# Cross-attention and routed experts: the row scales of two batches computed together on GpSimd, and steps of VectorE, ScalarE and TensorE reordered

### What is the reference?

```python
def _layernorm(x, axis=-1, eps=1e-05):
    m = jnp.mean(x, axis=axis, keepdims=True)
    v = jnp.var(x, axis=axis, keepdims=True)
    return (x - m) / jnp.sqrt(v + eps)
...
    C_q = Q @ Wq_d
    C_kv = K @ Wkv_d
    CqWqk = (C_q @ W_qk).reshape(b, n, H, LKV)
    scores = jnp.einsum('bnhl,bkl->bhnk', CqWqk, C_kv) / jnp.sqrt(...)
    attn = jax.nn.softmax(scores, axis=-1)
    V_up = (C_kv @ Wv_u).reshape(b, nkv, H, HD)
    out = jnp.einsum('bhnk,bkhd->bnhd', attn, V_up)
...
    logits = jnp.einsum('bsd,ed->bse', x, route_w)
    topk_v, topk_idx = jax.lax.top_k(logits, 1)
    route_weight = one_hot(topk_idx[..., 0], E) * topk_v
    h = jnp.einsum('bsd,erd->bser', x, A)
    wh = route_weight[..., None] * h
    out = jnp.einsum('bser,eor->bso', wh, Bw)
...
x = x + _L0_xattn_ref(_layernorm(x), ctx, ...)
x = x + _L0_ffn_ref(_layernorm(x), route_w, A, Bw)
```

### What was edited?

- GpSimd: `scale_x` and `scale_y` become `scales(bx, by)`, at the place of `scale_y`: one instruction adds EPS to both variances (now side by side in `mv`), one raises them to the powers of the two columns of `powers` (-0.5 for x, -1.0 for y, as before). The factors of the y side move into `SD` (y is scaled before it is squared) and `WF`.
- TensorE: x's transposed scale goes into O instead of T, and stands inside the queries, behind their fifth chunk, instead of ahead of the scores. The values no longer wait for r_bc; the next outputs do.
- ScalarE: r_bc is read behind the two v_hi instead of ahead of x_hi; yT_hi of the first half comes ahead of the second p_hi.
- VectorE: the first routing step stands between the reciprocals and the products of the attention output, the last one behind the first v_lo; the second v_lo comes ahead of q_lo.
- TensorE, iteration 2 alone: `heads(1, 1)` comes ahead of the first maxima.

```diff
...
     QS = 32.0
+    SD = 1.0 / E ** 0.5
+    WF = WS / AS ** 2
     SOFT = 1.0 / (WS * L ** 0.5)
...
         ymean = sb("ymean", [P, 1], f32)
-        ysq = sb("ysq", [P, 2], f32)
         top = sb("top", [P, 4], f32)
...
         bn = sb("bn", [P, 2, 6], f32)
-        mv = sb("mv", [P, 2, 2], f32)
+        mv = sb("mv", [P, 2, 4], f32)
         bn_last = sb("bn_last", [P, 2, 6], f32)
...
         wq_mm, wqc_ready, wqhi_ready, wqlo_ready = (sem(n) for n in ("wq_mm", "wqc_ready", "wqhi_ready", "wqlo_ready"))
-        xhi_ready, xlo_ready, r_ready, r_mm, rbc_ready, qs_ready = (sem(n) for n in (
-            "xhi_ready", "xlo_ready", "r_ready", "r_mm", "rbc_ready", "qs_ready"))
+        xhi_ready, xlo_ready, scaled, r_mm, rbc_ready, qs_ready = (sem(n) for n in (
+            "xhi_ready", "xlo_ready", "scaled", "r_mm", "rbc_ready", "qs_ready"))
         xThi_in = [sem(f"xThi_in{n}") for n in range(2)]
...
         pv_mm5, om_ready, o_ready = sem("pv_mm5"), sem("om_ready"), sem("o_ready")
-        y_ready2, y_mean, y_var, y_ln, y_scale = (sem(n) for n in (
-            "y_ready2", "y_mean", "y_var", "y_ln", "y_scale"))
+        y_ready2, y_mean, y_var, guarded = (sem(n) for n in ("y_ready2", "y_mean", "y_var", "guarded"))
         yT_mm2, yThi_ready2, yTlo_ready2 = sem("yT_mm2"), sem("yThi_ready2"), sem("yTlo_ready2")
...
             return M[:, 0:P] if b < 2 else M[:, P:2 * P]
+
+        def x_scaled(b):
+
+            return b - 1
+
+        def y_scaled(b):
+
+            return b + 2
+
+        def y_square(b):
+
+            return mv[:, (b + 1) % 2, 2:3]
 
...
 
-            def scale_x(b):
-                if live(b) and b >= 2:
-                    pool.wait_ge(x_stat, b + 1)
-                    wait(pool, r_mm, b - 2)
-                    part, stat = ln[:, 0, :], mv[:, b % 2, :]
-                    nc.gpsimd.tensor_scalar(part[:, 1:2], stat[:, 1:2], 1.0, EPS, ALU.mult, ALU.add).then_inc(x_ln, 1)
-                    pool.wait_ge(x_ln, 6 + b - 1)
-                    nc.gpsimd.tensor_tensor(part[:, 2:3], part[:, 1:2], powers[:, 0:1], ALU.pow).then_inc(r_ready, 1)
+            def scales(bx, by):
+                of_x = live(bx) and bx >= 2
+                if not of_x and not live(by):
+                    return
+                cols = slice(0 if of_x else 1, 2 if live(by) else 1)
+                base, result = ln[:, 1, 0:2][:, cols], ln[:, 1, 2:4][:, cols]
+                if of_x:
+                    pool.wait_ge(x_stat, bx + 1)
+                    wait(pool, r_mm, bx - 2)
+                    count, slot = x_scaled(bx), bx % 2
+                if live(by):
+                    wait(pool, wh_ready, by)
+                    count, slot = y_scaled(by), (by + 1) % 2
+                if by < NB - 1:
+                    if live(by):
+                        pool.wait_ge(y_var, by + 1)
+                    nc.gpsimd.tensor_scalar(base, mv[:, slot, 1:3][:, cols], 1.0, EPS, ALU.mult,
+                                            ALU.add).then_inc(guarded, 1)
+                else:
+                    pool.wait_ge(last_stat, 1)
+                    nc.gpsimd.tensor_scalar(base, mv_last[:, 1:2], 1.0, EPS, ALU.mult,
+                                            ALU.add).then_inc(guarded, 1)
+                pool.wait_ge(guarded, count)
+                nc.gpsimd.tensor_tensor(result, base, powers[:, cols], ALU.pow).then_inc(scaled, 1)
 
...
 
-            def scale_y(b):
-                if not live(b):
-                    return
-                wait(pool, wh_ready, b)
-                part = ln[:, 1, :]
-                if b < NB - 1:
-                    pool.wait_ge(y_var, b + 1)
-                    nc.gpsimd.tensor_scalar(part[:, 1:2], ysq[:, b % 2:b % 2 + 1], AS * AS / E, AS * AS * EPS,
-                                            ALU.mult, ALU.add).then_inc(y_ln, 1)
-                else:
-                    pool.wait_ge(last_stat, 1)
-                    nc.gpsimd.tensor_scalar(part[:, 1:2], mv_last[:, 1:2], AS * AS, AS * AS * EPS,
-                                            ALU.mult, ALU.add).then_inc(y_ln, 1)
-                pool.wait_ge(y_ln, b + 1)
-                nc.gpsimd.tensor_tensor(part[:, 2:3], part[:, 1:2], powers[:, 1:2], ALU.pow).then_inc(y_scale, 1)
-
             def c_low(b):
...
             def iteration(i):
-                scale_y(i - 5)
+                scales(i - 2, i - 5)
                 residual(i - 4, 0)
...
                     expert_weights_low()
-                scale_x(i - 1)
                 p_low(i - 3, 2)
...
 
-            scale_y(NB - 3)
+            scales(NB, NB - 3)
             residual(NB - 2, 0)
             residual(NB - 2, 1)
-            scale_y(NB - 2)
+            scales(NB, NB - 2)
             add_y(NB - 3, 0)
             add_y(NB - 3, 1)
-            scale_y(NB - 1)
+            scales(NB, NB - 1)
             add_y(NB - 2, 0)
...
                     wait(dve, xn_ready, min(b - 1, 2))
-                    wait(dve, r_ready, b - 3)
+                    wait(dve, scaled, x_scaled(b - 2))
                     for k in range(2):
...
                     dve.wait_ge(x_bn2, 2 * b + 2)
-                    nc.vector.bn_aggr(mv[:, b % 2, :], bn[:]).then_inc(x_stat, 1)
+                    nc.vector.bn_aggr(mv[:, b % 2, 0:2], bn[:]).then_inc(x_stat, 1)
 
...
 
-            def attention_output(b):
+            def attention_output(b, between=None):
                 if not live(b):
...
                 nc.vector.reciprocal(re, oe[:, :, :, HD]).then_inc(o_step2, 1)
+                if between is not None:
+                    route_top(between)
                 dve.wait_ge(o_step2, 2 * b + 2)
...
 
+            def logits(b):
+                return proj_bank(b)[:, ER:HR]
+
+            def tie(b):
+                return proj_bank(b)[:, 2 * P:2 * P + NX]
+
+            def route_top(b):
+                if live(b):
+                    dve.wait_ge(h_mm, b + 1)
+                    wait(dve, y_mean, min(b + 1, NB - 1))
+                    nc.vector.tensor_reduce(top[:, 0:1], logits(b), AX.X, ALU.max).then_inc(route4, 1)
+
+            def route_tie(b):
+                if live(b):
+                    dve.wait_ge(route4, 4 * b + 1)
+                    nc.vector.scalar_tensor_tensor(tie(b), logits(b), top[:, 0:1], prefer[:], ALU.is_equal,
+                                                   ALU.mult).then_inc(route4, 1)
+
+            def route_first(b):
+                if live(b):
+                    dve.wait_ge(route4, 4 * b + 2)
+                    nc.vector.tensor_reduce(top[:, 1:2], tie(b), AX.X, ALU.max).then_inc(route4, 1)
+
+            def route_weight(b):
+                if live(b):
+                    dve.wait_ge(route4, 4 * b + 3)
+                    nc.vector.tensor_scalar(rw[:], tie(b), top[:, 1:2], top[:, 0:1], ALU.is_equal,
+                                            ALU.mult).then_inc(route4, 1)
+
             def route(b):
-                if not live(b):
-                    return
-                dve.wait_ge(h_mm, b + 1)
-                wait(dve, y_mean, min(b + 1, NB - 1))
-                logits, tie = proj_bank(b)[:, ER:HR], proj_bank(b)[:, 2 * P:2 * P + NX]
-                nc.vector.tensor_reduce(top[:, 0:1], logits, AX.X, ALU.max).then_inc(route4, 1)
-                dve.wait_ge(route4, 4 * b + 1)
-                nc.vector.scalar_tensor_tensor(tie, logits, top[:, 0:1], prefer[:], ALU.is_equal,
-                                               ALU.mult).then_inc(route4, 1)
-                dve.wait_ge(route4, 4 * b + 2)
-                nc.vector.tensor_reduce(top[:, 1:2], tie, AX.X, ALU.max).then_inc(route4, 1)
-                dve.wait_ge(route4, 4 * b + 3)
-                nc.vector.tensor_scalar(rw[:], tie, top[:, 1:2], top[:, 0:1], ALU.is_equal,
-                                        ALU.mult).then_inc(route4, 1)
+                route_top(b)
+                route_tie(b)
+                route_first(b)
+                route_weight(b)
 
...
                 dve.wait_ge(route4, 4 * b + 4)
-                dve.wait_ge(y_scale, b + 1)
+                dve.wait_ge(scaled, y_scaled(b))
                 wait(dve, wT_mm, b)
-                nc.vector.scalar_tensor_tensor(wh[:], proj_bank(b)[:, 0:ER].rearrange("p (e r) -> p e r", e=NX), ln[:, 1, 2:3],
+                nc.vector.scalar_tensor_tensor(wh[:], proj_bank(b)[:, 0:ER].rearrange("p (e r) -> p e r", e=NX), ln[:, 1, 3:4],
                                                rw[:].unsqueeze(2).broadcast_to([P, NX, R]), ALU.mult,
...
                     wait(dve, f_mm2, 2 * b)
-                    nc.vector.scalar_tensor_tensor(w_lo[:], S[:, 0:P], WS, w_hi[:], ALU.mult,
+                    nc.vector.scalar_tensor_tensor(w_lo[:], S[:, 0:P], WF, w_hi[:], ALU.mult,
                                                    ALU.subtract).then_inc(wlo_ready, 1)
...
                 result(i - 5, 1)
-                attention_output(i - 3)
-                route(i - 4)
```

(40 more changed lines are left out.)

### Where does the old version spend its time?

One profiled execution on the slowest core, in us unless ns is written; L12 is line 12 of the kernel. 1 busy time (PEld: TensorE's weight loads), 2 busy tenths in 40 slices (PEclk: granted clock), 3 DMA queues, 4 the chain that ended last, 5 costly groups with the idle time before them and its releaser, 6 DMA issues.

```text
span 250.9 us, 9225 instructions
## 1 busy us (share of the span) xinstructions
PE 232.4 (93%) x3458; PEld 177.7 (71%) x3458; DVE 209.5 (84%) x430; ACT 194.9 (78%) x414; POOL 206.7 (82%) x219
## 2 busy tenths in 40 slices
PE   7798969889999999999999999999999999998873
PEld 7685856658686777768686878686777768685641
DVE  2395867858989898989899998989898989979984
ACT  2758968779797979797988979797979796877561
POOL 6456889998899999999999999999999999664062
PEclk9999999979999999999999999999999999999999
DMA  7999365996995969896988989889959696202005
GB/s 242 334 270 223 154 125 132 159 272 201 170 249 128 231 155 222 179 185 222 208 213 151 248 179 228 170 212 163 246 141 213 105 180 57 88 4 86 3 36 215
DMA packets 71931, 43.88 MB, mean 175 GB/s; under 512 B 63176, under 2 KB 65224, under 8 KB 71888
## 3 DMA queue, kind: packets, MB, share of 16 engines
q1 hardware_dynamic: 71888, 43.30, 76.8%
HBM read 19.69 MB, written 8.39 MB: 112 GB/s over the span
## 4 chain that ended last, share of the span: by engine, by line
PE 73%; ACT 9%; DVE 6%; issue 5%; POOL 5%; POOLq 0%; DVEq 0%; ACTq 0%
PE T L1224 6%; PE D L1137 4%; PE D L1175 4%; PE S L1240 3%; PE T L1160 3%; PE T L1120 3%; DVE v_lo L549 3%; ACT v_hi L845 3%; PE S L1242 3%; PE S L1241 3%; PE T L1161 3%; PE D L1184 3%; PE T L1122 3%; PE D L1179 2%; PE T L1121 2%
## 5 line engine op out<-in xcount | busy, mean ns | idle before, releaser
L438 POOL TENSOR_TENSOR p_lo<-prob,p_hi 128x512 f16<-128x512 f32 x60 | 68.3, 1160 | 4.6 <-ACT p_hi L864 4.3
L559 DVE TENSOR_REDUCE nmax<-D 128x8 f32<-128x1024 f32 x32 | 39.2, 1224 | 1.4 <-PE D L1137 0.4
L858 ACT ACTIVATE prob<-D 128x512 f32<-128x512 f32 x64 | 38.1, 601 | 1.8 <-PE D L1184 1.8
L445 POOL TENSOR_TENSOR y_sb<-x_sb,o_sb 128x512 f32<-128x512 f32 x30 | 37.8, 1285 | 2.0 <-DVE o_sb L599 0.3
L864 ACT ACTIVATE p_hi<-prob 128x512 f16<-128x512 f32 x64 | 39.4, 647 | 0.0
L431 POOL TENSOR_TENSOR c_lo<-c_sb,c_hi 128x1024 f16<-128x1024 f32 x15 | 32.0, 2136 | 0.0
L403 POOL TENSOR_TENSOR x_lo<-x_sb,x_hi 128x1024 f16<-128x1024 f32 x14 | 30.0, 2143 | 1.3 <-ACT x_hi L799 1.3
L549 DVE TENSOR_TENSOR v_lo<-T,v_hi 128x512 f16<-128x512 f32 x32 | 21.9, 688 | 6.8 <-ACT v_hi L845 6.7
L1211 PE MATMUL O<-v_hi,p_hi 128*128 128x65 f16 x224 | 26.1, 195 | 1.5 <-POOL p_lo L438 0.9
L1212 PE MATMUL O<-v_lo,p_hi 128*128 128x65 f16 x224 | 26.1, 193 | 0.0
L837 ACT ACTIVATE g_hi<-T 128x512 f16<-128x512 f32 x32 | 19.2, 601 | 8.8 <-PE T L1122 8.8
(11 more groups left out here) (189 smaller groups left out, 851.0 us busy)
## 6 DMA issues: line engine op xcount, KB each, us to landing
x_sb<-in_x_dram SPq DMA_DIRECT2D x16, 512.0 KB, 3.9
c_sb<-in_ctx_dram SPq DMA_DIRECT2D x16, 512.0 KB, 4.7
out_dram<-o_out SPq DMA_DIRECT2D x15, 512.0 KB, 2.9
y_sb<-in_L_xattn_Wq_d_dram SPq DMA_DIRECT2D x1, 512.0 KB, 5.7
wqk_f<-in_L_xattn_W_qk_dram SPq DMA_DIRECT2D x1, 512.0 KB, 7.5
wv_f<-in_L_xattn_Wv_u_dram SPq DMA_DIRECT2D x2, 256.0 KB, 8.7
o_sb<-in_L_ffn_A_dram SPq DMA_DIRECT2D x1, 512.0 KB
y_sb<-in_L_ffn_Bw_dram SPq DMA_DIRECT2D x1, 512.0 KB, 11.6
```

The costliest lines, as they stand in the source:

```text
L438: nc.gpsimd.tensor_tensor(p_lo[:, g, :], prob[:, g, :], p_hi[:, g, :], ALU.subtract).then_inc(plo_ready4, 1)
L445: nc.gpsimd.tensor_tensor(y_sb[:, b % RING, half(k)], x_sb[:, b % RING, half(k)], o_sb[:, b % 2, half(k)], ALU.add).then_inc(y_ready2, 1)
L559: nc.vector.tensor_reduce(nmax[:, :, G4 * j:G4 * j + G4], D[:].rearrange("p z (h t) -> p z h t", t=P), AX.X, ALU.max, negate=True).then_in ...
L858: nc.scalar.activation(prob[:, g, :], D[:, g % 2, :], ACT.Exp, scale=SOFT).then_inc(prob_ready4, 1)
```

### What were the times without the change?

| | |
|---|---|
| time, median of 3 runs | 252.61 us (251.71 to 252.75) |
| the profiled execution | 252.66 us, span 250.9 us |
| granted TensorE clock, mean | 0.992 of full speed |
| PE busy | 232.4 us, 93% |
| VectorE (DVE) busy | 209.5 us, 84% |
| GpSimd (POOL) busy | 206.7 us, 82% |
| ScalarE (ACT) busy | 194.9 us, 78% |
| chain that ended last | PE 73%, ACT 9%, DVE 6%, issue 5%, POOL 5% |

### What did the forecast say?

TensorE was taken to set the pace, with small holes left by other engines; 14 batches of 0.15 to 0.2 us, less some 0.2 us, gave about 2.3 us off 252.6: 250.3 us, range 247.6 to 253.0.

### What happened to the run time?

New time over old: 0.9939, so faster.

The changed kernel takes 250.7 us in the median of 20 runs (249.44 to 253.16); the kernel before, run beside it, takes 252.38 us (251.55 to 253.16). The ratio is 0.9939, with a 95% interval of 0.9924 to 0.9954. By that ratio it is 1.54 us less (1.16 to 1.92); between the two medians it is 1.68 us.

The account below looks back on a forecast made before the run.

Parts of the forecast that it names:

- The value of the place: ScalarE: r_bc moves from ahead of x_hi to behind v_hi, so v_lo and TensorE start 0.15 us sooner a batch.
- GpSimd's pair of 0.19 and 0.55 us less a batch: GpSimd: one scale pair fewer a batch only lengthens its 0.33 us wait for ScalarE's squares; worth nearly nothing.
- VectorE's new order and the earlier yT_hi: VectorE: second v_lo fills the 0.51 us wait for q_hi; later work moves forward, so the round follows, keeping the gain.
- The sum: Whole kernel: 0.15 to 0.2 us in 14 batches, 2.1 to 2.8 us, less some 0.2: about 2.3 off 252.6.
- VectorE's first routing step ahead of the attention output: VectorE: top's reduce ahead of o_sb, with the unshortened start and end, costs some 0.2 us in all.
- The rival: Transposed scale amid TensorE's queries: ScalarE waits before the second exp, losing 0.2 us in 14 batches; 255.4 us; slower 0.10.

### Why was the prediction right, and where it was not?

**The cause of the outcome.** ScalarE's row from the turned maxima (nmaxT) to v_hi runs without a hole, then VectorE makes v_lo, and only then may TensorE transpose y into the bank that the values held. TensorE sat idle 0.18 us for v_lo in each of eleven rounds. r_bc, ScalarE's copy of x's transposed scale, stood in this row and moved out of it, and the idle time fell to 0.04 us. With only r_bc and the transpose that feeds it moved in the kernel before, it took 250.71 us against 252.43 us (ratio 0.9928, 0.9904 to 0.9952), and a round went from 13.45 to 13.28 us; with everything else made and this left out, it took 252.58 us and a round 13.45 us. A spare copy of the same size put into the row ahead of x_hi, in the changed kernel, brought the round back to 13.47 to 13.48 us; behind v_hi it left the round at 13.28 to 13.29 us. So TensorE's new bank and its new place for the transpose do not give the gain without ScalarE's new place. No kernel has ScalarE's new place with TensorE's old one, so TensorE's own share is not measured by itself; its row gives 0.03 us of the 0.17, the transpose taking 0.11 us of the chain in place of 0.14.

**Step by step.**

- *The value of the place, 0.15 to 0.2 us a batch, read from the distance between the start of r_bc and the next start on ScalarE (0.15 us):* right. The round became 0.17 us shorter, v_hi 0.16 us earlier in it. The record of r_bc is 0.27 us long; taking that for its price would have given over one and a half times the gain. In part it was luck that the whole step counted: the prediction did not ask how long TensorE's own queries last, and they end only 0.04 us before the transposes of y now. The Trainium skill, "Perfetto Trace Analysis", section "Optimizing Scalar/DVE Operations", gives each ScalarE instruction a data-access overhead of about 51 ns of engine time on PSUM and 93 ns on SBUF, and says that the profiled latency is about twice that, since the write-acknowledgement half overlaps with the next instruction. The traces agree in direction and order: steps of 0.15 to 0.18 us for r_bc from PSUM, 0.20 us for the spare copy from SBUF, both with records near 0.3 us.
- *GpSimd's pair of 0.19 and 0.55 us less a batch is off the path:* right. With the two pairs apart and all else changed, the kernel took 250.62 us with the same round of 13.28 us. The saving turned into waiting: in the round around 121 us, GpSimd's wait for ScalarE's squares went from 0.33 to 0.85 us.
- *VectorE's new order and the earlier yT_hi (the copy of y transposed) let the rest of the round follow, and without them the gain would be eaten:* wrong. With the move of r_bc alone, VectorE's g_lo (the low half of the heads) began as late as before (9.00 us behind nmaxT) and the first maximum 0.08 us later than in the whole change, but TensorE took the second set of maxima at the same 11.24 us, since it had its own work until then; the first maximum had ended 0.43 us before. With VectorE's old order in the changed kernel the time was 250.9 us and the round 13.28 us. The prediction took VectorE's full row for a bound of the round; it had not looked at what TensorE still does between the first maximum and the next work that needs it.
- *The sum, 14 batches of 0.15 to 0.2 us, about 2.3 us off 252.6, so 250.3 us:* right in size per round, too large in rounds. The regular rounds are eleven, 147.96 us before and 146.12 us after, 1.84 us less; over the runs the change is 1.54 us (1.16 to 1.92). The start and the fill of the pipeline scatter by over a microsecond from one profiled kernel to the next and carry no part of the change that could be told apart. The measured 250.7 us is near the forecast, but the stated range went up to 253.0 us, above the time of the kernel before, so lying inside it says little.
- *VectorE's first routing step ahead of the attention output costs part of some 0.2 us:* it cost nothing that shows. From the reciprocals of the 14 heads to the first product 0.26 us pass in both kernels (120.56 to 120.82, and 121.02 to 121.28); the step stands inside that distance.
- *The rival, ScalarE waits for the transposed scale in the middle of the queries and falls back 0.2 us a batch:* did not happen, but only just. The transpose ended at 123.79 us and r_bc began at 123.83. The two v_hi ahead of it take 0.97 us from start to start in place of 0.95, so ScalarE may have waited 0.02 us. Between 60 and 220 us of the changed kernel r_bc waited longer, 0.3 us, once in twelve rounds. The prediction gave no reason for the transpose to come in time; that it did was luck.

### What carries over to other kernels?

When an engine's row runs without a hole up to what releases the bottleneck, move out of it every small instruction whose result is needed later; it is worth the distance between starts, not the length of its record, and nothing at all behind the release. It can be worth no more than the time that the bottleneck sits idle there: here 0.18 us, of which 0.04 are left, so the next instruction taken out of this row would give almost nothing. (That is an estimate from these rows.) Filling another engine's wait is worth nothing if that engine then waits for the same release: here VectorE's 0.51 us for q_hi went, and its wait for v_hi grew from 0.23 to 0.58 us. Before counting on a gain or a loss along a second engine, read whether its consumer was still busy when it arrived.

### What was not expected of the hardware?

**TensorE's clock in the start.** The profiled execution of the changed kernel, 251.88 us, is above its median of 250.7 us, and it starts late: its fourth nmaxT comes at 66.99 us, against 65.87 before. The head weights landed 8.9 us after their issue, against 7.5 us before; TensorE sat idle 1.59 us ahead of the first keys (0.79 us before), and then ran at half clock. Windows of both kernels, before and then after (columns: stretch and its length, busy of PE, PEld, DVE, ACT and POOL with instructions, granted clock, DMA share, GB/s):

```profile
12.00:14.50 2.50, 1.58 (x37) 1.50 (x38) 2.27 (x5) 0.47 (x2) 0.00 (x0) 1.00 1.03 220
14.50:17.50 3.00, 2.88 (x38) 2.62 (x36) 2.77 (x6) 2.82 (x5) 2.00 (x4) 1.00 1.07 264
```

```profile
12.00:14.50 2.50, 0.86 (x24) 0.77 (x24) 1.50 (x4) 1.13 (x4) 0.00 (x0) 1.00 1.05 193
14.50:17.50 3.00, 2.95 (x29) 2.69 (x31) 2.09 (x4) 0.92 (x4) 1.23 (x4) 0.53 1.06 237
```

The granted clock is 0.53 in the second stretch of the changed kernel, the lower of the two levels (1.2 of 2.4 GHz) for nearly all of it, and 1.00 before. The first head products followed each other in 0.11 us in place of 0.06. The first nmaxT came at 22.07 us, 2.12 us later than in the kernel before, though the program up to there differs only in rows that do not act yet. Of the six other kernels, the one with the spare copy behind v_hi shows the same: its head weights took 9.3 us to land, TensorE sat idle 2.07 us ahead of the first keys, the granted clock of the second stretch was 0.56, and the first nmaxT came at 22.45 us. In the other five the load took 7.1 to 7.9 us, the idle time was 0.78 to 0.79 us, the clock 1.00 and the first nmaxT at 19.88 to 21.14 us. So the late load, the longer idle time and the lower clock come together in eight traces of eight; no run delayed the load on purpose.

**A wider power on GpSimd.** The record of the power is 0.70 us long for two columns and 0.55 us for one, while the addition ahead of it takes 0.19 us for one or two columns. The Trainium skill says in "Perfetto Trace Analysis", section "GPSIMD Engine Instruction", that GpSimd's recorded spans are unreliable and that instructions are to be timed by the spacing of their starts. By it the wider power costs nothing that shows here. The pair ahead of the residual took 0.95 us up to the next start with one column (121.23 to 122.18 in the kernel before) and 0.95 us with two (121.71 to 122.66 in the kernel after), and the other pair, 0.79 us (129.20 to 129.99), is gone. But in both kernels o_sb, which the residual needs, had ended only 0.07 to 0.10 us before that next start (122.11 and 122.56), so a small extra cost of the second column could hide in this wait. With its input ready, the power of one column took 0.52 us to the next start (129.47 to 129.99); no round shows the wider one without the wait.
